# Cross-attention with layer norm on one core: two exponentials of ScalarE joined into one, behind the fourth shift

## The chip, the core and the metric

The kernel runs on 1 core of a Trainium2 chip. The metric is the device time in microseconds; the median of 3 runs of the kernel before is 464.73 us (464.24 to 465.14).

## The reference

Cut to what is computed (16 batches, 100 queries, 361 keys, width 512, 16 heads of 32, all fp32):

```python
def _L0_xattn_ref(hidden_states, audio_kv, audio_attention_mask, Wq, Wk, Wv, Wo, ln_gamma, ln_beta, gate):
    scale = HEAD_DIM ** (-0.5)
    a = _layer_norm(audio_kv, ln_gamma, ln_beta)
    Q = (hidden_states @ Wq.T).reshape(B, Tt, HEADS, HEAD_DIM).transpose(0, 2, 1, 3)
    K = (a @ Wk.T).reshape(B, Ta, HEADS, HEAD_DIM).transpose(0, 2, 1, 3)
    V = (a @ Wv.T).reshape(B, Ta, HEADS, HEAD_DIM).transpose(0, 2, 1, 3)
    scores = jnp.einsum('bhtd,bhsd->bhts', Q, K) * scale
    scores = jnp.where(mask, scores, jnp.float32(-jnp.inf))
    attn = jax.nn.softmax(scores, axis=-1)
    out = jnp.einsum('bhts,bhsd->bhtd', attn, V)
    out = out.transpose(0, 2, 1, 3).reshape(B, Tt, D)
    out = out @ Wo.T
    return hidden_states + jnp.tanh(gate) * out
```

## The kernel before

Each engine has its own list of instructions, written out by hand, and the engines meet only at semaphores. After the weights are split into a high and a low part and all queries are projected, the kernel goes through the 16 batches; here a step b means one pass of `for b in range(LAST - 1)` (LAST is 15), in which the attention of batch b runs beside the key and value projections of batch n = b + 1. Every fp32 product is made of three products of rounded parts (L374 to L376, `split_product`).

The 16 heads are four groups g of four heads. The tile `probs` holds for each group three chunks of keys by 4 x 100 queries, so 1200 columns a group, the groups side by side. A group passes through these stages:

- `scores` (TensorE, L519) makes the products of queries and keys; `keep_scores` (ScalarE, L765) copies them into `probs`, scaled, with the mask.
- `column_maximum` (VectorE, L1151 and L1155) takes the maximum over the three chunks, and GpSimd's all-reduce (L973) that over the partitions.
- `shift` (VectorE, L1160) subtracts it from the group's 1200 columns and raises `shifted`.
- `exponentials` (ScalarE, L772) waits for `shifted` to reach 4b + g + 1, takes the exponential in place and raises `probs_ready` by one.
- `values` (TensorE, L539) waits for `probs_ready` at 4b + g + 1 and multiplies by the values, 24 matmul records a group. The four groups run one behind the other at the end of TensorE's step, behind all projections. `add_chunks` (VectorE, L1168 and L1171) waits for the same semaphore and adds the three chunks, from which `probability_sums` (TensorE, L552) makes the softmax's denominators in the next step.

Steps 4 to 13 are the steps with an output piece: TensorE also multiplies an earlier quarter of the batches by Wo (`out_projection`) right ahead of `values`, and VectorE adds the residual (`finish_out`, L1200). In these steps ScalarE's list ends, as follows, at L920: the third exponential, the rounding of the second half of the normalised context of batch b + 2 (`keep_nT_hi`, L750), the fourth exponential, the values' last chunk (`keep_v`, L756) and, in steps that take statistics of the context, the squares (`key_variances`, L795). `key_means` (L779) and, in steps 4, 8 and 12, the four roundings of the attention (`split_attn_hi`, L815) stand ahead. Behind this comes `keep_scores(b + 1, 0)`.

VectorE's list at the same place is: `keep_k` of the last two key groups (L1145), `shift(b, 3)`, `keep_nT_lo` (L1138, which waits for `keep_nT_hi`), `add_chunks` of groups 1 and 2, in steps 4, 6 and 9 the last Newton steps of the layer norm (`norm_finish`), `add_chunks` of group 3, `finish_out`, and then the maxima of the next step.

Of the kernel before, what the change touches and what calls it, by code (L numbers as in the profile page):

```python
# [9 lines left out]
ACT = mybir.ActivationFunctionType  # L10
# [17 lines left out]
def xattn_program(nc, xT, ctx, ctxT, maskT_in, wqT, wkT, wvT, woT, gamma, beta, gate, outT):  # L28
# [5 lines left out]
    G = H // HG  # L34
# [9 lines left out]
    scale = HEAD_DIM ** -0.5  # L44
    LAST = B - 1
    NB = max(n for _, n, _ in NORM_GROUPS)


# [7 lines left out]
    with ExitStack() as stack:  # L56
# [3 lines left out]
        def sem(name):  # L60
            return stack.enter_context(nc.semaphore(name))
# [97 lines left out]
        def probs_of(b):  # L159
            return far_probs if b == LAST - 1 else probs  # L160
# [48 lines left out]
        shifted, probs_ready = sem("shifted"), sem("probs_ready")  # L209
# [15 lines left out]
        def group_of(b):  # L225
            return next(i for i, (first, n, _) in enumerate(NORM_GROUPS) if first <= b < first + n)
# [473 lines left out]
        def _(act):  # L700
# [27 lines left out]
            def keep_std(i, bank):  # L728
                n = NORM_GROUPS[i][1]
                act.wait_ge(std_in_psum, i + 1)  # L730
                if i >= 1:
                    act.wait_ge(std_out, 16 * i)
                nc.scalar.copy(std_rows[0:n * SC], bank[0:n * SC, 0:P]).then_inc(std_kept, 1)
# [7 lines left out]
            def keep_nT_hi(b, half):  # L741
                act.wait_ge(cT_in[half], 16 * b + 16)
                if half == 0:
                    if b == 1:
                        act.wait_ge(xT_used, DC * QN)
                    else:

                        act.wait_ge(v_in_psum, SC * (b - 1))
                at = slice(half * DC // 2, (half + 1) * DC // 2)
                nc.scalar.copy(nT_h[b % 2][:, at, 0:S], cT[:, at]).then_inc(nT_hi, DC // 2)  # L750

            def keep_v(b, c):
                if c == 0:
                    act.wait_ge(rstd_ready, group_of(b) + 1)
                act.wait_ge(v_in_psum, SC * b + c + 1)
                nc.scalar.activation(v_sb[0:rows[c], b % 2, c], v_bank(b, c)[0:rows[c]], ACT.Identity,  # L756
                                     scale=key_all[0:rows[c], b, 1, c:c + 1]).then_inc(v_kept, 1)

            def keep_scores(b, g):
                if g == 0 and b >= 1 and b != LAST - 1:  # L760

                    act.wait_ge(av_done, b if b < LAST else LAST - 1)
                act.wait_ge(s_in_psum, G * b + g + 1)
                for c in range(SC):
                    nc.scalar.activation(probs_of(b)[:, g, c].rearrange("p (j t) -> p j t", j=HG),  # L765
                                         ps_s[:, :, c * T:(c + 1) * T], ACT.Identity,
                                         bias=key_all[:, b, 0, c:c + 1],
                                         scale=key_all[:, b, 1, c:c + 1]).then_inc(s_kept, 1)

            def exponentials(b, g):  # L770
                act.wait_ge(shifted, G * b + g + 1)
                nc.scalar.activation(probs_of(b)[:, g], probs_of(b)[:, g], ACT.Exp, scale=scale).then_inc(probs_ready, 1)  # L772

            def key_means(b):

                act.wait_ge(ctx_in[b % 2], 32 * (b // 2) + 32)
                done = b - FIRST_ON_ACT
                for c in range(SC):
                    op = nc.scalar.activation(ctx_sb[0:rows[c], b % 2, c], ctx_sb[0:rows[c], b % 2, c], ACT.Identity,  # L779
                                              accum_out=key_sum[0:rows[c], c:c + 1])  # L780
                op.then_inc(summed, 1)
                act.wait_ge(summed, done + 1)
                nc.scalar.mul(key_mean[:], key_sum[:], -(D ** -1.5)).then_inc(mean_ready, 1)

            def key_variances(b):

                done = b - FIRST_ON_ACT
                i = group_of(b)
                slot = b - NORM_GROUPS[i][0]
                act.wait_ge(mean_ready, done + 1)  # L790
                if slot == 0:

                    act.wait_ge(std_ready, group_of(b) - 1)
                for c in range(SC):
                    op = nc.scalar.activation(ctx_sb[0:rows[c], b % 2, c], ctx_sb[0:rows[c], b % 2, c], ACT.Square,  # L795
                                              bias=key_mean[0:rows[c], c:c + 1], scale=D ** -0.5,
                                              accum_out=mean_var[0:rows[c], i % 2, slot, c, 1:2])
                op.then_inc(aggregated, 1)

            def keep_attn(b):  # L800
                act.wait_ge(sums_done, b + 1)
                if b == 0:

                    act.wait_ge(wo_lo, DC)
                else:
                    act.wait_ge(attn_scaled, b)
                nc.scalar.copy(attn_raw, ps_av[:, 0:GT + T]).then_inc(attn_kept, 1)

            def split_attn_hi(q, g):

                cols = QCOLS if q < QN - 1 else EARLY
                act.wait_ge(attn_scaled, min(QB * q + QB, LAST))
                if q >= 1:
                    act.wait_ge(out_in_psum, DC * q)
                nc.scalar.activation(attnTh[:, g, 0:cols], attnT[:, g, 0:cols], ACT.Identity,  # L815
                                     bias=v_bias[:, g:g + 1]).then_inc(attn_hi, 1)
# [49 lines left out]
            for b in range(LAST - 1):  # L866
                n = b + 1
                if b < QB:
                    taken = [s for s in range(B) if STATS_STEP[s] == b]
                    keep_nT_hi(b + 2, 0)  # L870
                    keep_scores(b, 0)
                    if b >= 1:
                        keep_attn(b - 1)
                    keep_scores(b, 1)
                    keep_nT_hi(b + 2, 1)
                    keep_v(n, 0)
                    for s in taken[:-1]:
                        key_means(s)
                    keep_scores(b, 2)
                    for i, (_, _, at) in enumerate(NORM_GROUPS):  # L880
                        if i >= 1 and at == b - 1:
                            keep_std(i, ps_av)
                    exponentials(b, 0)
                    keep_v(n, 1)
                    keep_scores(b, 3)
                    exponentials(b, 1)
                    exponentials(b, 2)
                    for s in taken[:-1]:
                        key_variances(s)
                    for s in taken[-1:]:  # L890
                        key_means(s)
                    exponentials(b, 3)
                    keep_v(n, 2)
                    for s in taken[-1:]:
                        key_variances(s)
                else:
                    taken = [s for s in range(B) if STATS_STEP[s] == b]
                    keep_scores(b, 0)
                    keep_v(n, 0)
                    keep_attn(b - 1)  # L900
                    keep_scores(b, 1)
                    for s in taken[:-1]:
                        key_means(s)
                    exponentials(b, 0)
                    keep_nT_hi(b + 2, 0)
                    keep_scores(b, 2)
                    for i, (_, _, at) in enumerate(NORM_GROUPS):
                        if i >= 1 and at == b - 1:
                            keep_std(i, ps_av)
                    keep_v(n, 1)  # L910
                    keep_scores(b, 3)
                    for s in taken[:-1]:
                        key_variances(s)
                    exponentials(b, 1)
                    if b % QB == 0 and b >= QB:
                        for g in range(G):
                            split_attn_hi(b // QB - 1, g)
                    for s in taken[-1:]:
                        key_means(s)
                    exponentials(b, 2)  # L920
                    keep_nT_hi(b + 2, 1)
                    exponentials(b, 3)
                    keep_v(n, 2)
                    for s in taken[-1:]:
                        key_variances(s)

            b = LAST - 1
# [484 lines left out]
```

## Time and profile before

| | |
|---|---|
| median of 3 runs | 464.73 us (464.24 to 465.14) |
| the profiled execution: its own time | 464.59 us |
| its span, first to last instruction | 462.8 us |
| granted TensorE clock, mean | 0.999 |
| TensorE busy | 457.2 us, 99% |
| VectorE busy | 375.0 us, 81% |
| ScalarE busy | 333.3 us, 72% |
| GpSimd busy | 116.8 us, 25% |

Busy time is that in which an instruction of the engine ran; weight loads of TensorE (PEld) are listed apart, since they overlap its matmuls. Times in the trace are counted from the start of the span. In a time line a row gives start, duration, engine, line and operation, and in brackets the idle time of the engine before it with what ended it; rows of one kind are merged, with their count behind the x. "issue" is idle time for which the trace shows nothing that was waited for.

### The profile page before, as it was taken

The numbers are of one execution on the slowest core, as the hardware profiler recorded it, in microseconds if no ns is written. First come the engines' busy times: TensorE is split into PE (matmuls) and PEld (weight loads), VectorE is DVE, ScalarE is ACT, GpSimd is POOL, SyncE is SP. The second block draws the span as 40 slices with busy tenths as digits, with TensorE's granted clock in tenths as the row PEclk, the third lists the DMA queues.
The fourth block names the chain that finished last, engine by engine and source line by source line (L and its number), as shares of the span: only waits on it lengthen the run. The fifth ranks groups of instructions, "written<-read, shape, count | busy, mean of one in ns | idle before, by whom it ended". The sixth has DMA issues, their size and how long they took to land.

```text
span 462.8 us, 13013 instructions
## 1 busy us (share of the span) xinstructions
PE 457.2 (99%) x5487; PEld 395.3 (85%) x5487; DVE 375.0 (81%) x646; ACT 333.3 (72%) x573; POOL 116.8 (25%) x71
## 2 busy tenths in 40 slices
PE   9999999999999999999999999999999999999997
PEld 8889888888888887888988888888888888889886
DVE  6387979896989799788969787897878597889882
ACT  4563757978797988997979979747576586759650
POOL 0000014151515140232323141313223231425600
PEclk9999999999999999999999999999999999999999
DMA  8987441323232321425043121212122123101101
GB/s 243 322 250 252 129 129 49 102 68 103 67 103 85 103 85 39 151 81 183 22 139 130 58 83 52 89 52 77 62 56 69 44 67 127 53 21 42 38 3 71
DMA packets 31906, 45.12 MB, mean 97 GB/s; under 512 B 5768, under 2 KB 24024, under 8 KB 31848
## 3 DMA queue, kind: packets, MB, share of 16 engines
q1 hardware_dynamic: 31848, 44.29, 30.3%
q8 instruction: 43, 0.70, 0.6%
q14 instruction: 15, 0.12, 0.1%
HBM read 40.24 MB, written 4.02 MB: 96 GB/s over the span
## 4 chain that ended last, share of the span: by engine, by line
PE 86%; DVE 8%; ACT 2%; DMA 1%; SPq 1%; issue 1%; POOL 1%; DVEq 0%; POOLq 0%; ACTq 0%
PE ps_w L374 22%; PE ps_w L375 20%; PE ps_w L376 20%; PE ps_s L519 10%; PE ps_av L539 6%; PE ps_av L552 2%; DMA v_all<-in_xT 1%; DVE maxima L1151 1%; DVE probs L1160 1%; PE ps_s L374 1%; PE ps_s L375 1%; PE ps_s L376 1%; DVE maxima L1155 1%; DVE q_sb L1160 1%; DVE recip_bc L1224 1%
## 5 line engine op out<-in xcount | busy, mean ns | idle before, releaser
L973 POOL PARTITION_ALL_REDUCE maxima<-maxima x64 | 115.7, 1808 | 302.0 <-DVE maxima L1155 302.0
L765 ACT ACTIVATE probs<-ps_s,key_all 128x400 f32<-128x400 f32 x180 | 110.2, 682 | 37.8 <-PE ps_s L519 37.6
L1160 DVE TENSOR_TENSOR probs<-probs,maxima 128x1200 f32<-128x1200 f32 x60 | 83.6, 1394 | 3.4 <-POOL maxima L973 3.4
L772 ACT ACTIVATE probs<-probs 128x1200 f32<-128x1200 f32 x60 | 72.2, 1204 | 19.2 <-DVE probs L1160 19.0
L519 PEld LDWEIGHTS ps_s<-q_sb,kT 32*128 32x128 f32 (+1 forms) x1536 | 46.2, 179 | 15.0 <-issue 14.3
L519 PE MATMUL ps_s<-q_sb,kT 32*128 32x100 f32 (+1 forms) x1536 | 56.9, 277 | 0.0
L1151 DVE TENSOR_TENSOR maxima<-probs 128x400 f32<-128x400 f32 x60 | 36.6, 610 | 19.9 <-ACT probs L765 19.4
L756 ACT ACTIVATE v_all<-ps_w,key_all 128x512 f32<-128x512 f32 (+1 forms) x47 | 32.0, 680 | 23.5 <-PE ps_w L376 23.5
L374 PE MATMUL ps_w<-wqh,wkh 128*128 128x362 f32 x128 | 43.6, 341 | 0.0
L376 PE MATMUL ps_w<-wqh,wkl 128*128 128x362 f32 x128 | 42.3, 331 | 0.0
L375 PE MATMUL ps_w<-wql,wkh 128*128 128x362 f32 x128 | 41.7, 325 | 0.0
L1155 DVE TENSOR_TENSOR maxima<-maxima,probs 128x400 f32<-128x400 f32 x60 | 34.5, 576 | 6.2
L374 PE MATMUL ps_w<-wvh,nTh 128*128 128x512 f32 (+1 forms) x96 | 39.1, 408 | 0.0
L374 PE MATMUL ps_w<-nTh,wkh 128*128 128x362 f32 x112 | 38.2, 342 | 0.0
L375 PE MATMUL ps_w<-wvl,nTh 128*128 128x512 f32 (+1 forms) x96 | 38.0, 396 | 0.0
L376 PE MATMUL ps_w<-wvh,nTl 128*128 128x512 f32 (+1 forms) x96 | 37.8, 394 | 0.0
L374 PE MATMUL ps_w<-wvh,wqh 128*128 128x512 f32 (+1 forms) x92 | 37.6, 409 | 0.1
L375 PE MATMUL ps_w<-nTl,wkh 128*128 128x362 f32 x112 | 36.8, 329 | 0.0
L376 PE MATMUL ps_w<-nTh,wkl 128*128 128x362 f32 x112 | 36.5, 326 | 0.0
L375 PE MATMUL ps_w<-wvl,wqh 128*128 128x512 f32 (+1 forms) x92 | 36.2, 393 | 0.0
L376 PE MATMUL ps_w<-wvh,wql 128*128 128x512 f32 (+1 forms) x92 | 36.1, 392 | 0.0
L1171 DVE TENSOR_TENSOR prob_sums<-prob_sums,probs 128x400 f32<-128x400 f32 x56 | 32.7, 584 | 1.9
(176 smaller groups left out, 945.5 us busy)
## 6 DMA issues: line engine op xcount, KB each, us to landing
cT<-in_ctxT SPq DMA_DIRECT2D x32, 361.0 KB, 3.1
ctx_sb<-in_ctx SPq DMA_DIRECT2D x16, 512.0 KB, 3.9
ctx_sb<-in_ctx SPq DMA_DIRECT2D x16, 210.0 KB, 4.4
std_bc<-std_scratch SPq DMA_DIRECT2D x16, 180.5 KB, 3.2
recip_bc<-recip_scratch SPq DMA_DIRECT2D x56, 50.0 KB, 1.9
v_all<-in_xT SPq DMA_DIRECT2D x3, 800.0 KB, 7.6
x_all<-in_xT SPq DMA_DIRECT2D x12, 200.0 KB, 3.1
out_columns_dram<-x_all SPq DMA_DIRECT2D x12, 200.0 KB, 2.3
```

The lines of the kernel that those rows point to most:

```text
L374: nc.tensor.matmul(dst, wh, mh, start=start, stop=False)
L375: nc.tensor.matmul(dst, wh, ml, start=False, stop=False)
L376: return nc.tensor.matmul(dst, wl, mh, start=False, stop=stop)
L519: last = nc.tensor.matmul(ps_s[0:rows[c], j, c * T:(c + 1) * T], kT[at, b % 2, g, c * P:c * P + rows[c]], q_sb[at, g, b * T:(b + 1) * T], ...
L756: nc.scalar.activation(v_sb[0:rows[c], b % 2, c], v_bank(b, c)[0:rows[c]], ACT.Identity, scale=key_all[0:rows[c], b, 1, c:c + 1]).then_inc ...
L765: nc.scalar.activation(probs_of(b)[:, g, c].rearrange("p (j t) -> p j t", j=HG), ps_s[:, :, c * T:(c + 1) * T], ACT.Identity, bias=key_all ...
L772: nc.scalar.activation(probs_of(b)[:, g], probs_of(b)[:, g], ACT.Exp, scale=scale).then_inc(probs_ready, 1)
L973: nc.gpsimd.partition_all_reduce(rowmax[:, g % 2], colmax[:, g % 2], P, bass.bass_isa.ReduceOp.max).then_inc(rowmax_ready, 1)
L1151: nc.vector.tensor_tensor(colmax[:, g % 2], probs_of(b)[:, g, 0], probs_of(b)[:, g, 1], ALU.max).then_inc(max_partial, 1)
L1155: nc.vector.tensor_tensor(colmax[:, g % 2], colmax[:, g % 2], probs_of(b)[:, g, 2], ALU.max).then_inc(colmax_ready, 1)
L1160: nc.vector.tensor_tensor(probs_of(b)[:, g], probs_of(b)[:, g], rowmax[:, g % 2:g % 2 + 1].to_broadcast([P, SC, GT]), ALU.subtract).then_i ...
L1171: nc.vector.tensor_tensor(prob_sums[:, g], prob_sums[:, g], probs[:, g, 2], ALU.add).then_inc(added, 1)
```

## The change

In steps 4 to 13 `exponentials(b, 2)` and `exponentials(b, 3)` are replaced by `last_exponentials(b)`: one activation over the 2400 columns of both groups, which waits for the fourth shift (`shifted` at 4b + 4) and raises `probs_ready` by two. It stands where the fourth exponential stood, behind `keep_nT_hi(b + 2, 1)`. Steps 0 to 3 and the last two batches keep four exponentials.

```diff
+            def last_exponentials(b):
+
+                act.wait_ge(shifted, G * b + G)
+                nc.scalar.activation(probs_of(b)[:, 2:G], probs_of(b)[:, 2:G], ACT.Exp, scale=scale
+                                     ).then_inc(probs_ready, 2)
...
                     for s in taken[-1:]:
                         key_means(s)
-                    exponentials(b, 2)
                     keep_nT_hi(b + 2, 1)
-                    exponentials(b, 3)
+                    last_exponentials(b)
                     keep_v(n, 2)
```

The order of ScalarE's instructions in step 4, from the second exponential to the first square, before; the semaphores that a row waits for stand in brackets:

```order
L772 ACTIVATE probs<-probs 128x1200 [waits shifted]
L815 ACTIVATE attn_split<-attn_all,kv_bias 128x400 [waits attn_scaled] x4
L779 ACTIVATE ctx_sb,key_sum<-ctx_sb 128x512 [waits ctx_in1]
L783 ACTIVATE key_mean<-key_sum 128x3 [waits summed]
L772 ACTIVATE probs<-probs 128x1200 [waits shifted]
L750 CAST nTh<-cT 128x2x361 [waits cT_in1]
L772 ACTIVATE probs<-probs 128x1200 [waits shifted]
L756 ACTIVATE v_all<-ps_w,key_all 105x512 [waits v_in_psum]
L795 ACTIVATE ctx_sb,mean_var<-ctx_sb,key_mean 128x512 [waits std_ready,mean_ready]
```

and the same place in the changed kernel (its lines below the change are six higher):

```order
L772 ACTIVATE probs<-probs 128x1200 [waits shifted]
L821 ACTIVATE attn_split<-attn_all,kv_bias 128x400 [waits attn_scaled] x4
L785 ACTIVATE ctx_sb,key_sum<-ctx_sb 128x512 [waits ctx_in1]
L789 ACTIVATE key_mean<-key_sum 128x3 [waits summed]
L750 CAST nTh<-cT 128x2x361 [waits cT_in1]
L777 ACTIVATE probs<-probs 128x2400 [waits shifted]
L756 ACTIVATE v_all<-ps_w,key_all 105x512 [waits v_in_psum]
L801 ACTIVATE ctx_sb,mean_var<-ctx_sb,key_mean 128x512 [waits std_ready,mean_ready]
```

The exponential ahead of the cast is gone, and the one behind it has twice the columns.

TensorE's order is the same in both kernels. At the end of step 5 it is:

```order
L376 MATMUL ps_w<-attn_split,wol 128x400
L539 MATMUL ps_av<-probs,v_all 32x100 [waits attn_kept,v_kept,probs_ready]
L539 MATMUL ps_av<-probs,v_all 32x100 x11
L539 MATMUL ps_av<-probs,v_all 32x100 [waits probs_ready]
L519 MATMUL ps_s<-q_sb,kT 128x100 [waits k_kept,s_kept]
```

The row with its wait for `probs_ready` stands there three times, once for each further group; the third of the four groups is now released together with the fourth.

## Rows read from the trace of the kernel before

**Rows 1.** The page, part 1: busy time of an engine, share, instructions.

```profile
PE 457.2 (99%) x5487; PEld 395.3 (85%) x5487; DVE 375.0 (81%) x646; ACT 333.3 (72%) x573; POOL 116.8 (25%) x71
```

**Rows 2.** The view of waits: waiter, releaser, us in total, times, longest.

```profile
ACT probs L772 <- DVE probs L1160: 19.0, 18, 1.8
```

**Rows 3.** Time line, end of step 4: VectorE, ScalarE, weight loads.

```profile
175.51 1.19 ACT L772 ACTIVATE probs<-probs 128x1200 f32<-128x1200 f32 x1
177.20 1.40 DVE L1160 TENSOR_TENSOR probs<-probs,maxima 128x1200 f32<-128x1200 f32 x1
178.63 1.21 ACT L772 ACTIVATE probs<-probs 128x1200 f32<-128x1200 f32 x1 [1.24 <-DVE probs L1160]
179.74 0.67 ACT L756 ACTIVATE v_all<-ps_w,key_all 105x512 f32<-105x512 f32 x1
178.16 1.54 PEld L539 LDWEIGHTS ps_av<-probs,v_all 128*32 128x32 f32 x72 [0.27 <-issue]
179.89 0.50 PEld L539 LDWEIGHTS ps_av<-probs,v_all 128*32 128x32 f32 x24 [0.18 <-ACT probs L772]
```

**Rows 4.** Groups of instructions by shape, ScalarE: count, busy us, mean ns.

```profile
L710 ACT CAST nTh<-v_all 128x400 fp32r<-128x400 f32 x16 | 8.1, 527 | 7.9 <-PE ps_av L376 4.2 <-DMA v_all<-in_xT 3.5
L750 ACT CAST nTh<-cT 128x722 fp32r<-128x722 f32 x14 | 11.0, 786 | 0.5 <-DMA cT<-in_ctxT 0.5
L772 ACT ACTIVATE probs<-probs 128x1200 f32<-128x1200 f32 x60 | 72.2, 1204 | 19.2 <-DVE probs L1160 19.0
```

**Rows 5.** Time line of weight loads in step 4, from 179.25 on.

```profile
179.14 0.56 PEld L539 LDWEIGHTS ps_av<-probs,v_all 128*32 128x32 f32 x24
```

**Rows 6.** Time line: fourth shift, values' weight loads, in steps 5, 6, 8, 10.

```profile
201.89 1.41 DVE L1160 TENSOR_TENSOR probs<-probs,maxima 128x1200 f32<-128x1200 f32 x1 [0.36 <-POOL maxima L973]
204.02 2.06 PEld L539 LDWEIGHTS ps_av<-probs,v_all 128*32 128x32 f32 x96 [0.26 <-issue]
...
226.52 1.40 DVE L1160 TENSOR_TENSOR probs<-probs,maxima 128x1200 f32<-128x1200 f32 x1
229.52 2.06 PEld L539 LDWEIGHTS ps_av<-probs,v_all 128*32 128x32 f32 x96 [0.26 <-issue]
...
278.72 1.40 DVE L1160 TENSOR_TENSOR probs<-probs,maxima 128x1200 f32<-128x1200 f32 x1
280.71 2.06 PEld L539 LDWEIGHTS ps_av<-probs,v_all 128*32 128x32 f32 x96 [0.26 <-issue]
...
328.15 1.41 DVE L1160 TENSOR_TENSOR probs<-probs,maxima 128x1200 f32<-128x1200 f32 x1 [0.36 <-POOL maxima L973]
331.89 2.06 PEld L539 LDWEIGHTS ps_av<-probs,v_all 128*32 128x32 f32 x96 [0.26 <-issue]
```

**Rows 7.** Time line: what runs and waits behind the step's end.

```profile
180.43 0.57 DVE L1168 TENSOR_TENSOR prob_sums<-probs 128x400 f32<-128x400 f32 x1
184.34 0.67 PEld L552 LDWEIGHTS ps_av<-prob_sums,head_rows 128*32 128x32 f32 x32 [0.37 <-DVE prob_sums L1171]
207.62 1.82 ACT L765 ACTIVATE probs<-ps_s,key_all 128x400 f32<-128x400 f32 x3
210.86 0.72 PEld L519 LDWEIGHTS ps_s<-q_sb,kT 32*128 32x128 f32 x24 [0.15 <-issue]
410.79 0.57 DVE L1151 TENSOR_TENSOR maxima<-q_sb 128x400 f32<-128x400 f32 x1 [1.12 <-ACT q_sb L765]
```

**Rows 8.** Time line, step 7: VectorE behind ScalarE's cast.

```profile
255.21 0.91 DVE L1138 TENSOR_TENSOR wql<-cT,wqh 128x722 fp32r<-128x722 f32 x1 [0.72 <-ACT wqh L750]
```

**Rows 9.** The page's slices of the clock; then the last stretch by windows.

```profile
PEclk9999999999999999999999999999999999999999
...
410.00:463.00 53.00, 48.95 (x816) 42.69 (x808) 38.95 (x56) 28.76 (x44) 16.80 (x8) 0.99 0.11 38
```

## The prediction

> **What bounds the kernel now.** First the page's busy times: TensorE is busy in 457.2 of 462.8 us, ScalarE in 333.3 [rows 1]. So a change to ScalarE's work counts only through the moment at which TensorE gets something from it. Then the view of waits: ScalarE waited 18 times, 19.0 us in total, for a shift of VectorE before an exponential [rows 2]. The exponentials of the later groups are tied to the shifts, not to ScalarE's load. Last the time lines around the end of a step, where TensorE multiplies the values (L539), for which it needs the exponentials. The reader should look there for the place where TensorE is not covered. In step 4 it is bare already: the last group's weight loads start at 179.89, 0.18 us late, released by the exponential that ran from 178.63 to 179.84 [rows 3]. Whatever makes a probability later at this place moves the end of the kernel.
>
> **What the change takes away.** Steps 4 to 13 (ten of them) have two operations of 128x1200 that become one of 128x2400. On ScalarE an exponential holds the queue for 1.11 us (178.63 to 179.74, when the next operation starts [rows 3]). One fused operation saves a start. It is bounded from three rows: a cast of 400 columns takes 527 ns, one of 722 takes 786, the exponential of 1200 takes 1204 [rows 4]. The slope is 0.80 ns a column between the first two and 0.87 between the last two, so 1200 further columns cost 0.97 to 1.05 us, and the fused operation takes 2.17 to 2.25 us; two full operations, 2.41 us, are the upper end, if nothing were saved. I take 2.22 (the slope over all three, 0.85), as it lies between nearest rows. Against 1.11 + 1.20 = 2.31 us for two operations back to back ScalarE thus gains about 0.1 us a step, 1 us in all, but beside TensorE's work: worth nothing on the path.
>
> The Trainium skill (ScalarE: Activation LUTs, section "What ACT_TABLE_LOAD costs") puts an ACTIVATE with immediate scale and bias at 186 ns + 0.833 ns a column. By that the fused one is estimated at 2.19 us, and the sum below would be 0.2 us smaller. The trace stands 18 ns above this rule at 1200 columns.
>
> **What it adds: the third group waits for the fourth shift, and both come out at the end.** Now the third group is done 1.21 us after its own start, whenever its own shift is ready; in step 4 its exponential ran at 175.51, long before TensorE came to it. In the changed kernel it starts with the fourth. Call S the end of the fourth shift, V the first weight load of the values. The exponential of the fourth group started 0.03 us after S (178.60 to 178.63), TensorE resumed 0.05 us after its end (179.84 to 179.89) [rows 3]. So the third group's loads can start at S + 0.03 + 2.22 + 0.05 = S + 2.30. TensorE comes to them at V + 0.98: in step 4 the 24 loads of the third group began at 179.14, V was 178.16 [rows 5, 3]. Its new wait in each step is therefore 1.32 us - (V - S), if above zero. ScalarE is free by S in every step: with the third exponential gone, the cast that stands before the fused one takes its place (in step 4 at 175.51, in step 8 about 1.1 us earlier than now) and is done well before S.
>
> - Step 4: S = 178.60, V = 178.16 [rows 3], V - S = -0.44, new wait 1.76 us. The third and fourth group's loads then need 2.06 - 0.98 = 1.08 us, as in a step without a wait [rows 6]. They end at 180.90 + 1.08 = 181.98 instead of 180.39: **+1.59 us**, the 0.18 us of the old wait being contained in the new.
> - Step 5: S = 203.30, V = 204.02, V - S = 0.72 [rows 6]: **+0.60**. Step 7 has the same 0.72: **+0.60**.
> - Step 8: S = 280.12, V = 280.71, V - S = 0.59 [rows 6]: **+0.73**. Step 12 has the same 0.59: **+0.73**.
> - Step 6: S = 227.92, V = 229.52, V - S = 1.60 [rows 6]; 0.28 us to spare. Step 9 has 1.64, 0.32 to spare. Steps 10 (2.33 [rows 6]), 11 and 13 have over a microsecond. No wait in these five.
>
> Sum: 1.59 + 0.60 + 0.60 + 0.73 + 0.73 = **4.25 us**.
>
> Do these waits add up? They do if each step's S and V move together. Every step resets: ScalarE's scores and VectorE's first reciprocal wait for what TensorE has just made, and S comes behind TensorE's key projections and scores of the same step. A wait at one step's end shifts all of the next by the same amount; no later wait of TensorE takes it back, since it has none to speak of until step 14.
>
> **Who else waits for the fused operation.** VectorE's sum of the third group (L1168) stood at 180.43 in step 4 and would now wait until 180.88, so 0.45 us; its queue then holds the normaliser's last steps, the fourth sum, the output piece and the next step's maxima. TensorE wants the fourth sum at 184.34, just in time [rows 7], but TensorE itself is 1.59 us later, so the 0.45 is covered; without that cover it would cost 0.45. In steps 6 and 9 to 13 VectorE loses about as much, and waits for ScalarE afterwards anyway: 1.12 us at 410.79 [rows 7] in step 14. ScalarE's queue behind the fused operation (keeping the values, the variances, the next scores) is up to 1.0 us later in step 4 and 0.6 in steps 5, 7, 8. The tightest is the next scores: started 207.62, 1.82 us long, ended 209.44, against TensorE's wish at 210.86 [rows 7], 1.4 us of cover. SyncE's transfers wait for the variances or the output piece and move by the same fractions; no engine waits for a transfer there. Last, the cast ahead of the fused operation comes earlier, and VectorE had waited 0.72 us for it in step 7 [rows 8]. That gain is real and lies off the path: VectorE's next wait eats it. POOL's queue is not passed by anything.
>
> The profiled execution took 464.59 us, 0.14 less than the median of 464.73. By the profile's own time the change gives 468.8; against the median 464.73 + 4.25 = 468.98, so I forecast **469.0 us**.
>
> **The rivals.** 0.2% (0.93 us) is about what a measurement of this kernel tells from no change.
>
> 1. *Forecast: TensorE waits in five steps.* 468.1 to 470.0. Its ends: a fused operation of 2.17 takes 5 x 0.05 = 0.25 off; one of 2.41 adds 5 x 0.19 = 0.95 (steps 6 and 9 stay just covered). Chance 0.84.
> 2. *The wait of step 4 alone.* If VectorE and ScalarE work ahead while TensorE stands, S comes earlier against V in the following step and the waits of 0.6 to 0.7 vanish there: 464.73 + 1.59 = 466.3. For it: the stall in step 4 is as long as two of the others together. Against: S follows TensorE's own products in each step, and steps 8 and 12 come after steps without a wait. With half of it the time is about 467.6. Chance 0.06.
> 3. *Not slower: ScalarE is what paces the steps.* Place: its queue across the step's boundary, where in step 5 it runs without a gap up to 207.62 [rows 7]. If TensorE's scores of the next step's second group waited for that queue, ten shorter operations would give back up to 10 x 0.1 = 1.0 us, and the third group's delay would be hidden if V - S were over 1.32 in all steps: 463.7 to 464.7. It decides once the kept scores end later than TensorE asks; they end 1.4 us before, and V - S is under 1.32 in five steps. Chance 0.03.
> 4. *More than the sum*: the compiler splits the fused operation or releases late, or VectorE's late sums of groups three and four hit TensorE too (up to 0.45 a step): 470 to 472. Chance 0.05.
> 5. *TensorE's clock falls during a wait.* The granted clock is full in every slice [rows 9], and 0.99 in the last stretch although TensorE stood for 4 us in total there, in short pieces. The new wait of 1.76 us is longer than the old 0.18 at that place. If the clock were down to 1.2 GHz for the fourth group, the scores and one value projection (180.4 to 184.3 in step 4, up to the row of L552 in [rows 7]), these 3.9 us would double: about 472.9. Chance 0.02. The Trainium skill (TensorE: Matmul & The Clock Gate, section "Part 1: The HAM clock gate") says that an idle array is taken down to 1.2 GHz; by that rule this rival is possible, and no row here shows a fall before the work has ended.
>
> **The numbers.** The likeliest is the first, 469.0. The range takes its ends and the near half of the second and fourth: 467.7 to 470.3. Slower by over 0.93 us: 0.84 + 0.06 + 0.05 + 0.02 = 0.97, of which I hold back 0.02 for what I have not seen: 0.95. Within: 0.03. Faster: 0.02.
>
> **What would show it.** In the profile after: L777 x10, about 2.2 us each; TensorE's loads L539 with a wait on ScalarE of some 1.7 us in step 4, 0.6 in steps 5 and 7, 0.7 in 8 and 12, none in the other five; a period between values of the steps that is longer by just these; busy TensorE unchanged at some 457 us, its clock full. It is wrong if the waits appear in fewer steps (rival 2), if they appear and the span does not grow, or if the fused operation is not near 2.2 us.

## The result, and the profile after

The changed kernel takes 468.9 us (median of 4 runs, 468.78 to 469.11), beside 464.82 us for the kernel before in the same comparison. The ratio is 1.0091, with a 95% interval of 1.0077 to 1.0105: 3.6 to 4.9 us slower. Forecast were 469.0 us, 4.25 us over before.

The page of the profile after, part 1:

```profile
PE 457.5 (98%) x5487; PEld 395.0 (85%) x5487; DVE 375.4 (80%) x646; ACT 332.5 (71%) x563; POOL 116.9 (25%) x71
```

Against [rows 1] TensorE's busy time has hardly moved (457.2 to 457.5 us), and ScalarE's fell by 0.8 us, over ten instructions fewer; the span grew from 462.8 to 467.3 us. What was added is standing time of TensorE. The view of waits says for what it stands:

```profile
ACT probs L777 <- DVE probs L1165: 22.0, 10, 3.8
PEld ps_av L539 <- ACT probs L777: 5.1, 7, 1.8
```

The first row is the waiting of the fused exponential for the fourth shift, ten times. The second did not exist before, when the values waited 0.18 us in all [rows 3]. Two of its seven waits are the usual pause of 0.26 us ahead of the values, put down to ScalarE; the other five, 4.55 us together, stand in the time lines of steps 4, 5, 7, 8 and 12 (weight loads of the values; the second row of each step is the third and the fourth group):

```profile
178.46 1.02 PEld L539 LDWEIGHTS ps_av<-probs,v_all 128*32 128x32 f32 x48 [0.27 <-issue]
181.27 1.02 PEld L539 LDWEIGHTS ps_av<-probs,v_all 128*32 128x32 f32 x48 [1.79 <-ACT probs L777]
...
205.92 1.02 PEld L539 LDWEIGHTS ps_av<-probs,v_all 128*32 128x32 f32 x48 [0.26 <-issue]
207.57 1.02 PEld L539 LDWEIGHTS ps_av<-probs,v_all 128*32 128x32 f32 x48 [0.63 <-ACT probs L777]
...
257.68 1.02 PEld L539 LDWEIGHTS ps_av<-probs,v_all 128*32 128x32 f32 x48 [0.26 <-issue]
259.33 1.02 PEld L539 LDWEIGHTS ps_av<-probs,v_all 128*32 128x32 f32 x48 [0.63 <-ACT probs L777]
...
283.75 1.02 PEld L539 LDWEIGHTS ps_av<-probs,v_all 128*32 128x32 f32 x48 [0.26 <-issue]
285.52 1.02 PEld L539 LDWEIGHTS ps_av<-probs,v_all 128*32 128x32 f32 x48 [0.75 <-ACT probs L777]
...
386.74 1.02 PEld L539 LDWEIGHTS ps_av<-probs,v_all 128*32 128x32 f32 x48 [0.26 <-issue]
388.51 1.02 PEld L539 LDWEIGHTS ps_av<-probs,v_all 128*32 128x32 f32 x48 [0.75 <-ACT probs L777]
```

The other five steps run through; step 9 stands for them:

```profile
310.06 2.06 PEld L539 LDWEIGHTS ps_av<-probs,v_all 128*32 128x32 f32 x96 [0.26 <-issue]
```

The fused operation itself, by the view of groups and for step 4 by the time line (VectorE's fourth shift, ScalarE, VectorE's sum of the third group):

```profile
L777 ACT ACTIVATE probs<-probs 128x2400 f32<-128x2400 f32 x10 | 22.1, 2212 | 22.0 <-DVE probs L1165 22.0
```

```profile
177.51 1.41 DVE L1165 TENSOR_TENSOR probs<-probs,maxima 128x1200 f32<-128x1200 f32 x1
179.01 2.21 ACT L777 ACTIVATE probs<-probs 128x2400 f32<-128x2400 f32 x1 [2.41 <-DVE probs L1165]
181.25 0.58 DVE L1173 TENSOR_TENSOR prob_sums<-probs 128x400 f32<-128x400 f32 x1 [0.42 <-ACT probs L777]
```

In step 4 the shift ends at 178.92, the operation runs from 179.01 to 181.22, and TensorE goes on at 181.27. In steps 4, 8 and 12 four roundings of VectorE (L1199, 2.27 us together) stand right ahead of this shift, in steps 5 and 7 it waits 0.36 us for GpSimd's all-reduce.

**A measure without the start.** The profiles differ by up to a microsecond before the change has any effect: the values of step 2 begin at 128.52 before and at 128.81 after, and between 128.18 and 129.14 in the profiles below. So I also compare the time from the first weight load of the values in step 2 to that in step 14. The rows of the kernel before, then of the changed kernel (the windows cut off some loads of step 2, not their start):

```profile
128.52 1.54 PEld L539 LDWEIGHTS ps_av<-probs,v_all 128*32 128x32 f32 x72 [0.38 <-issue]
...
432.40 2.06 PEld L539 LDWEIGHTS ps_av<-q_sb,v_all 128*32 128x32 f32 x96
```

```profile
128.81 1.28 PEld L539 LDWEIGHTS ps_av<-probs,v_all 128*32 128x32 f32 x60 [0.38 <-issue]
...
436.92 2.06 PEld L539 LDWEIGHTS ps_av<-q_sb,v_all 128*32 128x32 f32 x96
```

This is 303.88 us before and 308.11 us after. The difference is 4.23 us. By steps (each from its values to the next step's) it lies in 4 (25.86 to 27.46, +1.60), 5 (25.50 to 26.08, +0.58), 7 (25.50 to 26.07, +0.57), 8 (25.57 to 26.31, +0.74) and 12 (26.39 to 27.13, +0.74); none of the others moved by more than 0.01.

### The profile page after: what moved, and what is told of

Read it like the earlier page. It is cut to its first block, busy times and chain, and to the rows that moved or that the text cites. A ratio compares the mean times of both kernels' runs of the same rounds, so it can differ in the third digit from the quotient of the medians.

```text
span 467.3 us, 13013 instructions
## 1 busy us (share of the span) xinstructions
PE 457.5 (98%) x5487; PEld 395.0 (85%) x5487; DVE 375.4 (80%) x646; ACT 332.5 (71%) x563; POOL 116.9 (25%) x71
## 4 chain that ended last, share of the span: by engine, by line
PE 67%; DVE 17%; ACT 8%; issue 2%; POOL 2%; DMA 1%; SPq 1%; DVEq 0%; POOLq 0%; ACTq 0%
PE ps_w L374 17%; PE ps_w L375 15%; PE ps_w L376 15%; PE ps_s L519 9%; PE ps_av L539 5%; DVE probs L1165 5%; DVE maxima L1156 2%; ACT probs L777 2%; PE ps_av L552 2%; DVE maxima L1160 2%; POOL maxima L978 2%; ACT probs L765 2%; DMA v_all<-in_xT 1%; DVE kT L1150 1%; DVE attn_split L1199 1%
## 5 line engine op out<-in xcount | busy, mean ns | idle before, releaser
L772 ACT ACTIVATE probs<-probs 128x1200 f32<-128x1200 f32 x40 | 48.2, 1206 | 7.6 <-DVE probs L1165 7.5
L777 ACT ACTIVATE probs<-probs 128x2400 f32<-128x2400 f32 x10 | 22.1, 2212 | 22.0 <-DVE probs L1165 22.0
L1173 DVE TENSOR_TENSOR prob_sums<-probs 128x400 f32<-128x400 f32 x56 | 33.6, 600 | 4.2 <-ACT probs L777 4.2
L539 PE MATMUL ps_av<-probs,v_all 128*32 128x100 f32 (+1 forms) x1344 | 33.0, 250 | 3.4 <-ACT probs L777 3.4
```

The costliest lines, as they stand in the source:

```text
L539: last = nc.tensor.matmul(ps_av[at, g * T:(g + 1) * T], v_sb[0:rows[c], b % 2, c, h * HEAD_DIM:(h + 1) * HEAD_DIM], probs_of(b)[0:rows[c], ...
L1173: nc.vector.tensor_tensor(prob_sums[:, g], probs[:, g, 0], probs[:, g, 1], ALU.add).then_inc(partly_added, 1)
```

## The experiments

Each was compared with runs of the kernel before on the same chip; "stretch" is the measure just given. The edits of e1 to e5, e8 and e10 are to the changed kernel, those of e6 and e9 to the kernel before.

| run | median us | ratio to before, 95% | stretch us | against 303.88 |
|---|---|---|---|---|
| e1_covered | 464.76 | 1.0001 (0.9993 to 1.001) | 303.88 | 0 |
| e2_step4 | 466.62 | 1.0046 (1.0034 to 1.0059) | 305.47 | +1.59 |
| e3_late_wait | 466.39 | 1.0043 (1.0029 to 1.0057) | 305.87 | +1.99 |
| e4_scores_first | 466.35 | 1.0038 (1.0026 to 1.0051) | 305.58 | +1.70 |
| e5_cast_first | 464.72 | 1.0002 (0.9993 to 1.0011) | 303.88 | 0 |
| e6_three | 465.32 | 1.0018 (1.001 to 1.0027) | 304.86 | +0.98 |
| e8_scores_ahead | 465.62 | 1.002 (1.0011 to 1.0029) | 304.73 | +0.85 |
| e9_before_scores_ahead | 464.61 | 0.9998 (0.9989 to 1.0007) | 303.55 | -0.33 |
| e10_no_wait_left | 464.58 | 0.9995 (0.9986 to 1.0004) | 303.55 | -0.33 |

**e1_covered: fused only where the sum found no wait.**

```diff
-                    keep_nT_hi(b + 2, 1)
-                    last_exponentials(b)
+                    if b in (6, 9, 10, 11, 13):
+                        keep_nT_hi(b + 2, 1)
+                        last_exponentials(b)
+                    else:
+                        exponentials(b, 2)
+                        keep_nT_hi(b + 2, 1)
+                        exponentials(b, 3)
```

> The fused exponential only in the five steps in which I found it covered (6, 9, 10, 11, 13); steps 4, 5, 7, 8, 12 keep two. Theory (TensorE waits for the third group where V - S is under 1.32 us): no wait of TensorE, the time of the kernel before within 0.3 us. Rival that the fused operation costs the same everywhere (VectorE's late sums, the late release): half of the growth, some 2.1 us. Rival that ScalarE paces the steps: 0.5 us under before.

Measured: no change, in the ratio and in the stretch. Five fused operations, VectorE's late sums and the common release with them, are free where they are covered. The rival of an equal cost a step (2.1 us, a ratio of 1.0045) is outside the interval. ScalarE's five saved starts bring nothing either: the rival that ScalarE paces the steps would have shown in the stretch.

**e2_step4: fused only in step 4.**

```diff
+                    if b == QB:
+                        keep_nT_hi(b + 2, 1)
+                        last_exponentials(b)
+                    else:
...
```

> The fused exponential only in step 4. Theory: one wait of about 1.79 us at the values of the third group, the old 0.18 us wait gone, so +1.6 us, and the later steps as before. Rival that the later waits were children of the first: nothing tells it here but the sum with the next runs; if this alone gives +4 the rival holds, if it gives +1.6 each step pays for itself. Rival of equal cost a step: +0.4.

```profile
178.26 1.02 PEld L539 LDWEIGHTS ps_av<-probs,v_all 128*32 128x32 f32 x48 [0.26 <-issue]
181.08 1.02 PEld L539 LDWEIGHTS ps_av<-probs,v_all 128*32 128x32 f32 x48 [1.79 <-ACT probs L777]
205.73 2.06 PEld L539 LDWEIGHTS ps_av<-probs,v_all 128*32 128x32 f32 x96 [0.26 <-issue]
```

The wait is the same 1.79 us as in the changed kernel, and step 5 has none. Stretch +1.59, ratio 1.0046 (1.6 to 2.7 us). With the changed kernel's 4.23 us this leaves 2.64 us to steps 5, 7, 8 and 12, and e1 leaves nothing for the rest: the later waits are not children of the first, and each step pays for itself. That is a difference of two runs: no run fuses steps 5, 7, 8 and 12 without step 4.

**e3_late_wait: two operations again, both behind the fourth shift.**

```diff
-                nc.scalar.activation(probs_of(b)[:, 2:G], probs_of(b)[:, 2:G], ACT.Exp, scale=scale
-                                     ).then_inc(probs_ready, 2)
+                for g in (2, 3):
+                    nc.scalar.activation(probs_of(b)[:, g], probs_of(b)[:, g], ACT.Exp, scale=scale
+                                         ).then_inc(probs_ready, 1)
```

> In steps 4 to 13 two exponentials again, but both behind the fourth shift and the cast: the wait of the change without the fusion. Third group's loads at S + 1.28, fourth group's at S + 2.39. Theory: step 4 waits 0.74 and then 0.55 us (+1.1 over before), steps 5 and 7 wait 0.11 us, steps 8 and 12 wait 0.24 us for the fourth group: +1.8 us in all. If the late start alone were the cost, +4.2 as in the change; if only the common release were, 0.

```profile
177.95 1.02 PEld L539 LDWEIGHTS ps_av<-probs,v_all 128*32 128x32 f32 x48 [0.26 <-issue]
179.69 0.50 PEld L539 LDWEIGHTS ps_av<-probs,v_all 128*32 128x32 f32 x24 [0.72 <-ACT probs L778]
180.78 0.50 PEld L539 LDWEIGHTS ps_av<-probs,v_all 128*32 128x32 f32 x24 [0.59 <-ACT probs L778]
...
281.76 1.54 PEld L539 LDWEIGHTS ps_av<-probs,v_all 128*32 128x32 f32 x72 [0.26 <-issue]
283.80 0.50 PEld L539 LDWEIGHTS ps_av<-probs,v_all 128*32 128x32 f32 x24 [0.50 <-ACT probs L778]
```

So of the change's 4.23 us the late start of the third group makes 2.0, and the fusion, by which nothing comes out before all 2400 columns are done, the other 2.2. Step 4 waits as worked out (0.72 and 0.59 for 0.74 and 0.55), and so do steps 5 and 7 (their loads take 2.17 us instead of 2.06, for the expected 0.11) and 12 (0.25 for 0.24). Step 8 does not: it waits 0.50 us for the expected 0.24. Here TensorE stood for only 0.11 us in step 7, while ScalarE came 0.62 us late to its next scores (260.40 for 258.80, beside values 0.98 us later). VectorE's rows behind that step's end show it:

```profile
261.68 0.57 DVE L1157 TENSOR_TENSOR maxima<-probs 128x400 f32<-128x400 f32 x1 [1.61 <-ACT probs L765]
263.85 0.78 DVE L1184 RECIPROCAL recips<-attn_all 128x100 f32<-128x100 f32 x1 [0.92 <-ACT attn_all L814]
264.73 1.41 DVE L1166 TENSOR_TENSOR probs<-probs,maxima 128x1200 f32<-128x1200 f32 x1
```

In the kernel before, the same three rows begin at 260.08, 262.80 and 263.49. The values of step 7 begin 0.98 us later in e3 (255.21 to 256.19), the first maximum 1.60, the shift of the first group 1.24: 0.26 us of delay is left over against them. VectorE carries it on to the fourth shift:

```profile
280.01 1.40 DVE L1166 TENSOR_TENSOR probs<-probs,maxima 128x1200 f32<-128x1200 f32 x1
```

It ends at 281.41, 0.35 us before the values begin, where [rows 6] have 0.59. These 0.24 us are what the expected wait lacked.

**e4_scores_first: other work of TensorE between the second and the third group.**

```diff
                 n = b + 1
-                scores(b, 0)
+                if b <= QB:
+                    scores(b, 0)
                 v_projection(n, 0)
...
                 for g in range(G):
+                    if g == 2 and QB <= b < LAST - 2:
+                        scores(n, 0)
                     values(b, g)
```

> The changed kernel with TensorE's scores of the next step's first group put between the values of the second and of the third group in steps 4 to 12: 0.82 us of other work ahead of the wait. Theory: the waits of steps 5, 7, 8, 12 (0.63 to 0.75) vanish, that of step 4 shrinks to about 0.97; +0.8 us over before, up to +1.3 if the split costs a further pause of 0.15 us a step. If the cost were on ScalarE's or VectorE's own path it stays at +4.2.

The waits went as expected (0.91 us left in step 4, none in 5, 7, 8 and 12), but the stretch is 1.70 us over before and not 0.8. Further pauses had been allowed for, but only up to 1.3 us in all, and that bound was added wrongly: nine pauses of 0.15 us are 1.35 us on top of the 0.8. The time lines of weight loads in step 6, first of e4, then of the kernel before, name the rest:

```profile
230.26 1.02 PEld L539 LDWEIGHTS ps_av<-probs,v_all 128*32 128x32 f32 x48 [0.26 <-issue]
231.43 0.72 PEld L519 LDWEIGHTS ps_s<-q_sb,kT 32*128 32x128 f32 x24 [0.15 <-issue]
232.25 1.02 PEld L539 LDWEIGHTS ps_av<-probs,v_all 128*32 128x32 f32 x48
233.42 0.19 PEld L374 LDWEIGHTS ps_w<-wvh,nTh 128*128 128x128 f32 x1 [0.15 <-issue]
```

```profile
229.52 2.06 PEld L539 LDWEIGHTS ps_av<-probs,v_all 128*32 128x32 f32 x96 [0.26 <-issue]
231.73 0.72 PEld L519 LDWEIGHTS ps_s<-q_sb,kT 32*128 32x128 f32 x24 [0.15 <-issue]
232.55 0.19 PEld L374 LDWEIGHTS ps_w<-wvh,nTh 128*128 128x128 f32 x1
```

After values the rows show a pause of 0.15 us, after scores none. In two pieces the values have two such pauses. The eight steps 5 to 12 became 0.09 to 0.14 us longer each, 0.94 us together; step 4, with its wait of 0.91 us and one more pause, became 0.77 us longer.

**e5_cast_first: only the move of the cast.**

```diff
                     keep_nT_hi(b + 2, 1)
-                    last_exponentials(b)
+                    exponentials(b, 2)
+                    exponentials(b, 3)
```

> Of the change only the move of the cast: cast, third exponential (behind its own shift), fourth exponential. Theory: nothing on TensorE's path, 0 within 0.3 us of the kernel before. Rival that the earlier cast helps (VectorE's 0.7 us waits for it in steps 5 and 7 go): up to 1 us less. Rival that the third exponential behind the cast is what hurts: more than 0.5 us over.

Nothing, in time and stretch: the part of the change that was costed at zero is zero. In step 7 VectorE no longer waits 0.72 us for the cast, but it waits 0.99 us for the next step's first scores, where it had waited 0.19.

**e6_three: three groups in one operation, in two covered steps.**

```diff
+                    if b in (10, 11):
+                        keep_nT_hi(b + 2, 1)
+                        act.wait_ge(shifted, G * b + G)
+                        nc.scalar.activation(probs_of(b)[:, 1:G], probs_of(b)[:, 1:G], ACT.Exp, scale=scale
+                                             ).then_inc(probs_ready, 3)
...
```

> The kernel before, but in steps 10 and 11, in which the fused pair was covered, the second, third and fourth group are one operation of 3600 columns behind the fourth shift. It should last 1.20 + 2 x 1.01 = 3.22 us. The second group's loads can start at S + 3.30 and are asked for at V + 0.49, so the wait is 2.81 - (V - S): 0.48 us in step 10 (V - S = 2.33), 0.45 in step 11 (2.36). Theory: +0.9 us in all. Rival that late exponentials cost nothing so late in the kernel: 0.

```profile
329.40 3.21 ACT L924 ACTIVATE probs<-probs 128x3600 f32<-128x3600 f32 x1 [4.21 <-DVE probs L1167]
```

```profile
332.67 1.54 PEld L539 LDWEIGHTS ps_av<-probs,v_all 128*32 128x32 f32 x72 [0.52 <-ACT probs L924]
...
358.73 1.54 PEld L539 LDWEIGHTS ps_av<-probs,v_all 128*32 128x32 f32 x72 [0.49 <-ACT probs L924]
```

Waits of 0.52 and 0.49 us for the worked out 0.48 and 0.45, in steps that had none. The rule (ready time against asked time, both from V and S) holds in a place where it had said "covered" for two groups and "not covered" for three.

**e8_scores_ahead: the changed kernel, with the scores ahead of all four groups.**

```diff
-                if b == LAST - 2:
-                    scores(LAST - 1, 0)
+                if b >= QB:
+                    scores(n, 0)
                 for g in range(G):
                     values(b, g)
```

with the first piece of e4's edit.

> The changed kernel with TensorE's scores of the next step's first group ahead of all four groups' values in steps 4 to 13, so that values stay in one piece. The run with the scores between the values lost 0.10 to 0.14 us a step to a further pause. Theory: these pauses go, the waits of steps 5, 7, 8, 12 stay away, step 4 keeps about 0.9 us of its wait: +0.8 us over before. If the 0.1 a step came from the scores' early place and not from the split: +1.7 again.

Stretch +0.85, ratio 1.002 (0.5 to 1.3 us), half of e4's: the values stay in one piece and the extra pauses are gone. Step 4 keeps 0.96 us of its wait. A wait of 0.24 us is left in step 8 that the sum did not have:

```profile
281.87 1.02 PEld L539 LDWEIGHTS ps_av<-probs,v_all 128*32 128x32 f32 x48
283.13 1.02 PEld L539 LDWEIGHTS ps_av<-probs,v_all 128*32 128x32 f32 x48 [0.24 <-ACT probs L778]
```

**e9_before_scores_ahead: the kernel before with the same place of the scores.** The edit is that of e8.

> The kernel before with the same place of the scores. Theory: only the old wait of 0.18 us in step 4 goes, so 0.2 us less, which cannot be told from no change. If the scores' place costs by itself, 0.1 us in each of nine steps: +0.9.

No change that the median tells; the stretch is 0.33 us shorter, 0.18 of it the old wait in step 4.

**e10_no_wait_left: e8 with two operations again in steps 4 and 7.**

```diff
-                    keep_nT_hi(b + 2, 1)
-                    last_exponentials(b)
+                    if b not in (4, 7):
+                        keep_nT_hi(b + 2, 1)
+                        last_exponentials(b)
+                    else:
+                        exponentials(b, 2)
+                        keep_nT_hi(b + 2, 1)
+                        exponentials(b, 3)
```

> The changed kernel with the scores ahead of all values, and two exponentials again in steps 4 and 7 only; eight steps stay fused. In the run with the scores ahead, step 8 kept a wait of 0.24 us that my sum did not have. Theory: it came from step 7, whose fused operation made ScalarE's next scores and with them VectorE's queue 0.3 us late against TensorE; with step 7 unfused the wait in step 8 goes and no fused step has any: 464.6, that is the time of the kernel before within 0.3 us, and 0.1 to 0.2 below it at best. Rival that step 8's wait is its own: 0.24 us remain there in the trace.

Step 8, itself unchanged, has lost its wait, so it came from step 7. VectorE's reciprocal, first shift and fourth shift in step 8, of e8:

```profile
263.14 0.78 DVE L1184 RECIPROCAL recips<-attn_all 128x100 f32<-128x100 f32 x1 [0.84 <-ACT attn_all L814]
264.09 1.41 DVE L1166 TENSOR_TENSOR probs<-probs,maxima 128x1200 f32<-128x1200 f32 x1 [0.17 <-POOL maxima L979]
...
279.38 1.40 DVE L1166 TENSOR_TENSOR probs<-probs,maxima 128x1200 f32<-128x1200 f32 x1
```

and of e10:

```profile
263.15 0.78 DVE L1189 RECIPROCAL recips<-attn_all 128x100 f32<-128x100 f32 x1 [1.43 <-ACT attn_all L814]
263.85 1.35 DVE L1171 TENSOR_TENSOR probs<-probs,maxima 128x1200 f32<-128x1200 f32 x1
...
279.07 1.40 DVE L1171 TENSOR_TENSOR probs<-probs,maxima 128x1200 f32<-128x1200 f32 x1
```

TensorE is at the same time in both (values of step 8 at 281.87 and 281.88), and so is the reciprocal. But in e8 the maxima came late from ScalarE's scores, GpSimd's all-reduce ended late, and the first shift began 0.24 us later, the fourth 0.31 us later. The same lateness is still there in e10 in steps 6 and 9, which follow fused steps: against e9 their fourth shift ends 0.31 and 0.36 us closer to the values, but stays covered. The stretch is that of e9: eight fused steps cost nothing once TensorE has the scores to do first, five of them (6, 9, 10, 11, 13) free anyway and three (5, 8, 12) by this order. At 0.9995 (0.9986 to 1.0004) e10 cannot be told from the kernel before, and no version here is measurably faster than it.

## Why the prediction was right

- **Its first step**, that ScalarE's work counts only through TensorE, held: ScalarE's busy time fell by 0.8 us and the kernel got slower by 4.1. The gain costed at nothing is nothing (e1).
- **The fused operation's duration**: 2.22 us taken, 2.21 measured. The sentence on the Trainium skill (ScalarE: Activation LUTs, "What ACT_TABLE_LOAD costs") estimated 2.19; the trace stands above this rule by 18 ns at 1200 columns (1204) and by 27 ns at 2400 (2212). The slope from 1206 to 2212 ns is 0.838 ns a column.
- **S + 2.30 and V + 0.98**: V - S in step 5 is now 0.70 and in step 8 0.59 (for 0.72 and 0.59). The third group was ready at S + 2.35, not 2.30: the fused operation starts 0.09 us after the shift's end (178.92 to 179.01), not 0.03. In return the last 48 loads need 1.02 us after a wait, not 1.08. The two slips nearly cancel, and that is luck: +1.60, 0.58, 0.57, 0.74, 0.74 us by steps, for the forecast 1.59, 0.60, 0.60, 0.73, 0.73. Sum 4.23 for 4.25.
- **The covered steps** are those that were named, and e1 shows them free. VectorE's sum of the third group waits 0.42 us in step 4 for the 0.45 worked out, and no wait of TensorE for it follows.
- **The rivals**: the wait of step 4 alone (rival 2) falls with the profile after, which has four more waits, and with e2, which gives +1.6 us and leaves 2.6 to the other steps. ScalarE as the pace (3) falls with e1. More than the sum (4) did not come. TensorE's clock (5) stayed full in every slice of the page after, also over the wait of 1.79 us (granted clock 1.00 from 179.40 to 181.30 and in the windows behind it).
- **What was argued too strongly** is that every step resets. It does in the changed kernel, since TensorE's own waits cover ScalarE's lateness: in step 7 ScalarE's next scores are late, but TensorE is too. Where TensorE stands less or not at all (e3, e8, e10), 0.24 to 0.36 us of ScalarE's lateness pass through the maxima and the all-reduce into the next step's fourth shift. The cover of 1.4 us at 210.86 [rows 7] was the right test for TensorE's scores, and the wrong one for VectorE's first maximum, which behind step 7 had waited only 0.19 us for these scores. With shorter waits of TensorE, as in e3 and e8, the sum is short by this. In the change itself step 7 became 0.57 us longer and ScalarE came 0.60 us late to the next scores; the prediction has both figures but never compares them, so that they match is luck too.
- **Two smaller slips.** The lower end of the forecast's own range, 468.1, lies 0.6 us below what its one named term gives (469.0 - 0.25 = 468.7); nothing in the text accounts for the rest. And the stall of step 4, 1.59 us, is longer than any two of the others together (at most 1.46), not as long.

## What to carry to other kernels

Joining operations of an engine that is not the bound saves one start each, here 0.1 us of ScalarE's time, and makes the early part wait for the late part's input and for the whole length. Before doing it, set the time at which the bounding engine asks for each part against the time at which the joined one is ready, step by step: 1.32 us - (V - S), with S the end of the fourth shift and V the first load of the values, gave five waits and five zeros that all came true. Where the bounding engine is not itself made to wait, follow the joined engine's delay into the next step too: in e3 it came back there as 0.24 us, in e8 as 0.31 us. If a part is not covered, move other ready work of the bounding engine in front of the whole group that waits, not into its middle.

## What the runs showed that I had not expected

- TensorE pauses 0.15 us after the values' small matmuls before whatever comes next, and not after the scores; one more pause of this kind cost 0.09 to 0.14 us a step (e4 against the kernel before). What makes the pause the trace does not say: it stands as "issue".
- The scatter of the time between the profiles lies ahead of the stretch: the values of step 2 begin anywhere from 128.18 to 129.14 us, while the stretch behind is the same to the hundredth in kernels without a difference on the path (303.88 three times, 303.55 twice). Effects of 0.3 us can be read in such a stretch that no median shows.
